# Attention's head norms and factors in two halves, the second half's worked out between the first groups of attention

## The edit

The squares, sums, factors and scales are made by halves. VectorE now sums the first half, works out its factors and scales its q and k before it reads tiles 5 to 7; the first half's values are scaled after the first four copies of transposed q and k. VectorE's work for the second half stands in groups 0 and 1 of attention, and what was there (the norm of the condition) moves one group on. ScalarE squares the second half's tiles after it has made the first half's high parts, and makes the second half's two high parts behind the exponentials 5 and 6, not ahead of the first one. GpSimd starts on the second half when its factors are there.

```diff
-            pool.wait_ge(sem("qks_ready"), 2)
+            pool.wait_ge(sem("factors_ready"), 2)
...
-            for t in range(NT):
-                act.wait_ge(sem("qkv_raw"), t + 1)
-                A.activation(SQ[:, :].rearrange("p (k t d) -> p k t d", k=3, t=NT)[:, :, t, :], qkv[:, :, t, :],
-                             ACT.Square).then_inc(sem("sqh_ready"), 1)
-
+            def row_squares(n):
+
+                for t in range(HT * n, HT * n + HT):
+                    act.wait_ge(sem("qkv_raw"), t + 1)
+                    A.activation(SQ[:, :].rearrange("p (k t d) -> p k t d", k=3, t=NT)[:, :, t, :], qkv[:, :, t, :],
+                                 ACT.Square).then_inc(sem("sqh_ready"), 1)
+
+            row_squares(0)
             ada_terms(1)
             for k in range(2):
                 act.wait_ge(sem("qk_scaled"), k + 1)
                 v, hi, lo = qk_parts(0, k)
                 A.activation(hi.bitcast(F32R), v, ACT.Copy).then_inc(sem("qk_high"), 1)
+            row_squares(1)
...
-            for k in range(2):
-                second_high(k)
             for n in range(B * NH // 2):
...
                              ACT.Exp, scale=1.0 / math.sqrt(HD)).then_inc(sem("exp_done"), 1)
+                if 5 <= n < 7:
+                    second_high(n - 5)
...
-            def head_factors():
...
-                settle()
-                rsqrt(inv, sq, scr, A_MAX, read=("factors_ready", 1))
-                step(V.tensor_scalar(rows(inv), rows(inv), 1.0, C_HEAD, ALU.min, ALU.mult))
-                step(V.tensor_tensor(heads(inv), heads(inv), rows(inv).unsqueeze(3).to_broadcast([P, 2, 3 * HT, NH]),
-                                     ALU.min))
+            def head_factors(n, part):
+
+                h = slice(n * HR, (n + 1) * HR)
+                y, q, t, w = inv[:, h], sq[:, h], scr[:, h], third[:, 0:HR]
+                heads = y[:, 0:3 * W].rearrange("p (t h) -> p t h", h=NH)
+                rows = y[:, 3 * W:HR]
+                if part == 0:
+                    settle()
+                    rsqrt_guess(y, q)
+                    rsqrt_square(y, q, t, A_MAX, ("factors_ready", 1) if n == 0 else None)
+                elif part == 1:
+                    rsqrt_quads(t, w, A_MAX)
+                    rsqrt_finish(y, t, w, A_MAX)
+                else:
+                    step(V.tensor_scalar(rows, rows, 1.0, C_HEAD, ALU.min, ALU.mult))
+                    last = V.tensor_tensor(heads, heads, rows.unsqueeze(2).to_broadcast([P, 3 * HT, NH]), ALU.min)
+                    if n == 0:
+                        step(last)
+                    else:
+                        tell(last, "factors_ready", 2)
 
             qkv_rows(0, 5)
             head_norms(0)
-            qkv_rows(5, NT)
             row_heads(0)
-            head_norms(1)
-            row_heads(1)
-            head_factors()
+            for part in range(3):
+                head_factors(0, part)
             for k in range(2):
                 v, f = head_values(0, k)
                 tell(V.tensor_tensor(v, v, f, ALU.mult), "qk_scaled", k + 1)
-            dve.wait_ge(sem("pool_a"), 4)
-            for par in range(2):
-                dst, v, f = v_part(0, par)
-                V.tensor_tensor(dst, v, f, ALU.mult).then_inc(sem("vs_ready"), 1)
+            qkv_rows(5, NT)
...
             for n in range(2 * TB):
                 qkT_copy(n)
+            dve.wait_ge(sem("pool_a"), 4)
+            for par in range(2):
+                dst, v, f = v_part(0, par)
+                V.tensor_tensor(dst, v, f, ALU.mult).then_inc(sem("vs_ready"), 1)
...
-                if 1 <= grp <= COND_PARTS:
-                    cond_norm(grp - 1)
+                if grp == 0:
+                    head_norms(1)
+                    row_heads(1)
+                    head_factors(1, 0)
+                elif grp == 1:
+                    head_factors(1, 1)
+                    head_factors(1, 2)
+                elif grp <= COND_PARTS + 1:
+                    cond_norm(grp - 2)
```

## The computation

```python
def logmap0(x):
    n = _norm(x)
    return jnp.arctanh(jnp.clip(n, EPS, MAX_TANH_ARG)) * x / n
def expmap0(v):
    n = _norm(v)
    return jnp.tanh(n) * v / n
def _to_heads(p):                       # 16 heads of 8 columns
    t = logmap0(p).reshape(B, S, H, HD) * (BETA_H / BETA_N)
    return expmap0(jnp.transpose(t, (0, 2, 1, 3)))
...
q = _to_heads(plin(xm, w_q, b_q))       # k and v in the same way
qt, kt, vt = (logmap0(q), logmap0(k), logmap0(v))
scores = jnp.einsum('bhqd,bhkd->bhqk', qt, kt) / math.sqrt(HD)
attn = jax.nn.softmax(scores, axis=-1)
out_h = expmap0(jnp.einsum('bhqk,bhkd->bhqd', attn, vt))
```

## Baseline

| what | value |
|---|---|
| median of 3 runs | 345.41 us |
| profiled execution, its own time | 345.58 us |
| its span in the trace | 343.5 us |
| PE busy | 302.6 us (88%) |
| DVE busy | 278.5 us (81%) |
| ACT busy | 201.2 us (59%) |
| POOL busy | 61.9 us (18%) |
| chain that ended last | PE 54%, DVE 22%, issue 12%, ACT 7% |

### Its profile

One profiled execution on the slowest core, in us unless ns is written; L12 is line 12 of the kernel. 1 busy time (PEld: TensorE's weight loads), 2 busy tenths in 40 slices (PEclk: granted clock), 3 DMA queues, 4 the chain that ended last, 5 costly groups with the idle time before them and its releaser, 6 DMA issues.

```text
span 343.5 us, 5573 instructions
## 1 busy us (share of the span) xinstructions
PE 302.6 (88%) x1588; PEld 213.5 (62%) x1588; DVE 278.5 (81%) x758; ACT 201.2 (59%) x374; POOL 61.9 (18%) x67
## 2 busy tenths in 40 slices
PE   7795689988999885999799999999999999895296
PEld 4362345544799572577468888888888887531136
DVE  4979846655889769799989999899999998568994
ACT  3322777787362128787556666666666664449731
POOL 6000496000000000130122222222222223000020
PEclk9996989999875666999999999999999999999589
DMA  5700000002800000121887687777777730000002
GB/s 142 193 17 0 0 2 2 3 2 75 263 0 1 2 0 1 24 52 45 214 190 161 173 173 185 169 174 175 178 173 173 170 81 3 0 0 0 0 1 63
DMA packets 34484, 28.17 MB, mean 82 GB/s; under 512 B 20947, under 2 KB 30175, under 8 KB 34336
## 3 DMA queue, kind: packets, MB, share of 16 engines
q1 hardware_dynamic: 34464, 27.93, 33.8%
HBM read 27.13 MB, written 0.79 MB: 81 GB/s over the span
## 4 chain that ended last, share of the span: by engine, by line
PE 54%; DVE 22%; issue 12%; ACT 7%; SPq 2%; POOL 1%; DMA 1%; POOLq 1%; DVEq 0%; ACTq 0%
PE PS L768 35%; PE PS L608 3%; DVE pmax L1908 3%; PE PS L595 3%; PE PS L580 2%; ACT pexp L1035 2%; SPq L317 2%; PE PS L926 2%; PE PS L909 2%; POOL wsplit L443 1%; DMA gate_w<-in_L_ffn_gate_w_dram 1%; DVE nh L1452 1%; ACT SQ L1057 1%; DVE qkv L1967 1%; ACT SQ L1001 1%
## 5 line engine op out<-in xcount | busy, mean ns | idle before, releaser
L768 PE MATMUL PS<-hTs,wsplit 128*128 128x512 f32 x384 | 98.4, 394 | 1.6 <-POOL wsplit L443 1.6
L768 PEld LDWEIGHTS PS<-hTs,wsplit 128*128 128x128 f32 x384 | 71.8, 188 | 20.2 <-POOL wsplit L443 2.0
L443 POOL TENSOR_TENSOR wsplit<-BIG,wsplit 128x384 fp32r<-128x384 f32 x32 | 33.3, 1042 | 154.9 <-ACT wsplit L1163 101.1
L1125 ACT ACTIVATE SQ<-PS 128x512 f32<-128x512 f32 x57 | 34.3, 601 | 40.6 <-PE PS L768 40.6
L768 PE MATMUL PS<-qkT,wsplit 128*128 128x512 f32 x192 | 54.8, 398 | 1.6 <-DVE qkT L1846 1.5
L1766 DVE TENSOR_TENSOR PS<-SQ,PS 128x512 f32<-128x512 f32 x57 | 39.7, 696 | 11.3 <-PE PS L768 9.5
L768 PEld LDWEIGHTS PS<-qkT,wsplit 128*128 128x128 f32 x192 | 35.7, 188 | 11.7 <-DVE qkT L1846 3.6
L1846 DVE TENSOR_TENSOR qkT<-PS,qkT 128x512 fp32r<-128x512 f32 x57 | 39.0, 684 | 0.8 <-ACT qkT L1132 0.7
L1852 DVE TENSOR_TENSOR PS<-PS,BIG 128x512 f32<-128x512 f32 x57 | 39.3, 690 | 0.0
L1132 ACT ACTIVATE qkT<-PS 128x512 fp32r<-128x512 f32 x57 | 34.1, 599 | 2.3 <-DVE PS L1852 2.1
L1035 ACT ACTIVATE pexp<-PS 128x1024 f32<-128x1024 f32 x32 | 30.7, 1026 | 7.8 <-PE PS L595 7.4
(11 more groups left out here) (363 smaller groups left out, 485.0 us busy)
## 6 DMA issues: line engine op xcount, KB each, us to landing
BIG<-cw_dram SPq DMA_DIRECT2D x60, 256.0 KB, 4.1
BIG<-in_L_cond_W_dram SPq DMA_DIRECT2D x1, 2048.0 KB, 9.0
BIG<-in_L_ffn_We_gate_dram SPq DMA_DIRECT2D x32, 64.0 KB, 3.4
BIG<-in_L_ffn_We_up_dram SPq DMA_DIRECT2D x32, 64.0 KB, 3.1
BIG<-in_L_ffn_We_down_dram SPq DMA_DIRECT2D x32, 64.0 KB, 3.0
xt<-in_x_dram SPq DMA_DIRECT2D x1, 512.0 KB, 4.0
w_ada<-in_L_cond_w_ada_dram SPq DMA_DIRECT2D x1, 384.0 KB, 3.7
w_f<-in_L_cond_w_f_dram SPq DMA_DIRECT2D x1, 256.0 KB, 4.2
```

Source lines behind the costliest of these rows:

```text
L443: G.tensor_tensor(wsplit[:, j, :, 1, :], ringw[:, j, :, :], wsplit[:, j, :, 0, :].bitcast(F32), ALU.subtract).then_inc(sem("w_split"), 1)
L768: m = T.matmul(dst, w[:, cw_, 0:n], x[:, cx, :], start=(start and i == 0), stop=(stop and i == 2), skip_group_check=skip)
L1125: A.activation(sil[0:m, par, :], PS[0:m, par, :], ACT.Silu).then_inc(sem("silu_done"), 1)
```

## A guess before measuring

VectorE's chain was to set the pace up to the first scores, then TensorE, ScalarE close behind. 1.3 us won are given back; 345.41 + 0.8 is about 346.2 us, some wait perhaps overlapping: 346.0 us, range 344.0 to 347.8.

## Timing with the edit

The edit hardly moved the run time (+0.43%).

The changed kernel took 346.13 us, the median of 20 runs (345.49 to 348.67), against 345.21 us (343.17 to 347.02, 20 runs) for the kernel before on the same chips. The ratio is 1.0043, with a 95% interval of 1.0023 to 1.0062: slower by about 1.5 us (the medians differ by 0.92 us, the means by 1.44 us). Its profiled execution, the second slowest of the 20, took 348.57 us, with a span of 346.4 us.

A forecast was written before the change was run, and what follows sets the result against it.

The forecast's parts named there:

- four matmuls for the clock: TensorE ahead of the transposes: still wait for tile 7, read near 32.0 us, so transposes start near 37.2 us.
- within 0.3%: Whole kernel: the outcome in which its time changes by no more than 0.3% either way; chance 0.45.
- slower the next likely: Whole kernel: the outcome in which it gets slower by over 0.3%; chance 0.33.
- VectorE's path would shorten: VectorE ahead of attention: without the second half's sums and at half width, first low parts ready about 4.6 us earlier.
- A factor instruction at half width: VectorE's factor chain ahead of attention: a link of 204 columns takes about 0.37 us, where 408 columns take 0.58 us.
- The gain at the first scores: Start of attention on TensorE: first scores near 40.9 us instead of 42.19 us, 1.3 us won.
- the matmuls' length: TensorE ahead of the transposes: the four matmuls issued for its clock take 5.18 us.
- the second half's chain: First groups of attention: factors near 48.9 us, then scale and high parts, making TensorE some 0.8 us late.
- exponential 7: ScalarE in attention, counted from 0: ends near 54.1 us, before about 52.8 us; TensorE needs it for scores 9 and values.
- no slack to regain it: TensorE in attention: the some 0.8 us it comes out late stay lost to the end.
- ScalarE's wait: ScalarE in the first groups: in order, it waits for GpSimd's first scale until near 50.0 us, delaying its later exponentials.

## Afterwards

### Why the prediction was right, and which of its sizes were off

The main cause of the outcome: the change takes 4.7 us from VectorE's path to the first low parts, but TensorE gets 0.56 us of it, because its four matmuls for the clock still wait for tile 7, which is now read later; and the second half's work, moved into the first groups, then holds TensorE there, 13.81 us from the first scores to the values of group 3 instead of 11.96 us. In the trace TensorE is 1.3 us late at these values and 1.1 us late at the end of attention. With the second half's sums and factors left out, which also puts its high parts ahead of the exponentials, the trace had the same start of the scores and as much lower clock in every stage, and attention ended 1.17 us sooner. The times say 0.43% (1.0043, interval 1.0023 to 1.0062). Releasing the four matmuls early, with nothing else changed, brought the kernel to 342.99 us, ratio 0.9943 (0.9915 to 0.9970): 1% of the time hung on that one wait.

The prediction said 346.0 us against 345.4 us, most likely within 0.3%, with slower the next likely; 346.13 us was measured, and the ratio lies just beyond 0.3% on the slower side. That the two times are 0.1 us apart is in part luck: 0.6 us of loss were forecast, and 1.5 us were measured by the ratio, 0.92 us by the medians, from a kernel before whose median had come down to 345.21 us. Point by point:

- That VectorE's path would shorten by about 4.6 us was right: 4.7 us. A factor instruction at half width took 0.37 us, as estimated.
- That the four matmuls for the clock would then hold back the transposes was right, and it is the step that carried the forecast: the low parts ended at 36.40 us, and the transposes started only behind the matmuls, at 40.0 us. The gain at the first scores was put at 1.3 us and was 0.56 us. The mis-sized term is the matmuls' length, taken as 5.18 us from the trace before: it was 5.80 us in the trace after, 6.59 us in a run without the second half's factors, and 3.70 us in two of three runs that released them early, right behind the work ahead of them, at the upper level throughout; in the third, where TensorE fell to the lower level as they began, it was 5.40 us. The block's length goes with the level that TensorE is granted over it. The matmuls also started 8.85 us behind the sums, where they had started 8.09 us behind them.
- That the second half's chain (factors, scale, high parts, low parts) would make scores 9 and the values of group 3 late was right in size: some 0.8 us late was said, 1.3 us was seen in the trace after, where the values stand 31.86 us behind the start of the first sums instead of 30.57 us. The end of this chain fits as well: exponential 7 was put 1.3 us later, and by the traces it ended about 1.6 us later, counted from the sums. The wait that was to cause it, ScalarE's for GpSimd's first scale, did not show in the changed kernel's own trace: there ScalarE had idled 2.61 us for scores that came late at TensorE's lower clock, the scale was done by the time ScalarE asked, and the two high parts of 1.06 us between the exponentials did the rest. It showed where TensorE kept the upper level: with the norm of the condition moved four groups later (346.14 us) ScalarE stood 1.83 us for the scale and TensorE 1.26 us for exponential 7, as the prediction has it. In that trace, though, TensorE made the loss up by the end of attention (72.11 us behind the sums, as in the kernel before); that it has no slack to regain it held in the changed kernel's own trace (1.3 us late at group 3, 1.1 us at the end of attention) and not in this one.
- That ScalarE's wait is the point where it happens was too narrow. With the high parts taken out from between the exponentials the kernel took 347.20 us (1.0060), with the second half's factors worked out ahead of the first copies 347.44 us (1.0075): the next link of the chain ended last each time. With the matmuls released early, leaving out the second half's sums and factors and scaling the first half's values earlier took the ratio from 0.9943 (0.9915 to 0.9970) to 0.9904 (0.9872 to 0.9937), although the scores started 0.67 us later. The intervals overlap a little, and the traces differ by only 0.2 us at the values of group 3, so how much of this is the chain's isn't shown.
- What the prediction did not weigh is TensorE's lower clock in the first groups: 6.8 us of it between the first scores and the values of group 3, where the kernel before had 3.4 us. It comes behind groups in which TensorE waits between short pieces of work, and it is not bound to the edit: the run with the norm of the condition put later had the same order on TensorE and none of it. With the chain left out, the stretch was 11.86 us with 3.4 us of lower clock and 12.89 us with 6.8 us. With the chain in, it was 13.77 us with none and 13.81 us with 6.8 us. So up to the values of group 3 the chain sets the longer time whatever the clock does, and the clock sets it once the chain is gone. By the end of attention both count: with the chain in, 72.11 us behind the sums with none of the lower clock in the groups and 73.19 us with 6.8 us of it; at 6.8 us without the chain, 72.02 us.

What stays open: leaving out the second half's factors at the changed kernel's own start of the scores gave ratios of 1.0017 (0.9987 to 1.0048) and, with the first half's values scaled earlier, 1.0045 (1.0017 to 1.0073), not below 1.0043 by more than the intervals, although both traces end attention level with the kernel before. What the executions without a trace lost is not shown. Their mean granted clock doesn't settle it: at 0.911 the changed kernel took 346.60 to 346.88 us and the kernel before, beside the first four runs, 346.62 to 346.91 us; at 0.925 they took 345.81 to 345.96 and 343.21 to 344.85 us. So how the loss of 0.43% divides between chain and clock over all executions isn't settled.

### What to carry to other kernels

When work ahead of a stage is cut in half, look for what else that stage's first instruction waits for: here a wait for the last tile, on matmuls issued only for the clock, kept 4 us of the gain from TensorE. Work that is moved behind the start must be done before its last consumer asks, and its chain runs over four engines: add it up to its last link, since shortening one link alone only names the next. Before reading a difference of half a per cent from two traces, set them to a common start and compare the granted clock of the stretch.

### What the runs showed of the hardware

A VectorE operation with two inputs in SBUF that runs beside a GpSimd operation on SBUF can take many times as long: the scale of the first half's values took 0.75 us in the changed kernel, and 4.70 and 4.58 us when it met GpSimd's low parts, ending with them; a square of 4 rows took 2.38 us beside them and 0.28 us with GpSimd idle. The copies of transposed q and k, which read PSUM, took 0.69 us beside the same GpSimd work. The Trainium skill, "SBUF — State Buffer", section "Who interferes with whom", says that a VectorE instruction with two SBUF inputs contends with a GpSimd instruction that reads SBUF, and that the order of issue decides which of the two blocks. The traces agree for GpSimd's operations with two inputs: where VectorE's pair took 4.70 us, VectorE's two instructions started at 36.8 and 38.9 us, each just behind one of GpSimd's (36.3 and 38.7 us), and ended at 41.52 us, 0.3 us behind GpSimd's second (41.23 us), while GpSimd's pair took 4.7 to 4.9 us with them or without. For one with a single input they do not: in two traces the square of 4 rows ran inside GpSimd's rounding step of 1.50 us (one input of 128x384) and took 0.28 us there too.
